# Handling the expert loop's first rows among the last attention pair's steps

**Profile.** How to read it: one execution, slowest core, us unless ns; L and a number is a source line. 1 busy time by engine, 2 the same in 40 slices (tenths; PEclk the granted TensorE clock), 3 DMA queues, 4 the chain that set the end, 5 groups by cost and what they waited for, 6 DMA issues and landing times.

```text
span 421.4 us, 8624 instructions
## 1 busy us (share of the span) xinstructions
PE 366.0 (87%) x2263; PEld 307.2 (73%) x2264; DVE 261.3 (62%) x831; ACT 186.3 (44%) x537; POOL 242.6 (58%) x211
## 2 busy tenths in 40 slices
PE   0599996979998999699537999999999999999991
PEld 0483475757875777378326999999999999999891
DVE  4888245998626999999607555555555555555540
ACT  1541236635411454223454555555555555555541
POOL 3501556565654445982429866666656666665664
PEclk9999998989999999799759999999999999999997
DMA  8991212122128933129731677767667676676644
GB/s 268 340 318 31 76 64 89 64 76 77 64 100 262 264 107 102 50 62 261 209 103 47 109 118 107 114 108 111 114 105 116 105 111 114 102 121 104 86 51 50
DMA packets 49015, 51.40 MB, mean 122 GB/s; under 512 B 5472, under 2 KB 46048, under 8 KB 48992
## 3 DMA queue, kind: packets, MB, share of 16 engines
q0 software_dynamic: 14640, 19.34, 27.6%
q1 hardware_dynamic: 34352, 31.78, 27.0%
HBM read 29.67 MB, written 21.43 MB: 121 GB/s over the span
## 4 chain that ended last, share of the span: by engine, by line
PE 68%; DVE 18%; issue 5%; ACT 4%; DMA 2%; SPq 1%; POOLq 0%; DVEq 0%; ACTq 0%
PE bank L1264 57%; PE bank L1630 4%; PE bank L1648 4%; DVE pr L1210 2%; DMA x_all<-in_L_attn_x 1%; DVE q L1050 1%; DVE q L1047 1%; ACT x_all L671 1%; DVE l L1074 1%; DVE idx L1252 1%; DMA out_rows<-y,idx 1%; ACT wgu_hi L722 1%; DVE pr L1190 1%; ACT lex L739 1%; DVE xr L1217 1%
## 5 line engine op out<-in xcount | busy, mean ns | idle before, releaser
L649 POOL DMA_INDIRECT out_rows<-y,idx x79 | 121.9, 1543 | 64.3 <-ACT y L833 46.1
L627 POOL DMA_INDIRECT xn_by_expert<-x_all,slot_i x64 | 66.3, 1036 | 20.4 <-issue 15.7
L1248 DVE SCALAR_TENSOR_TENSOR act<-bank,xg,sg 128x224 f32<-128x224 f32 x79 | 35.6, 450 | 59.5 <-ACT sg L820 59.5
L1264 PE MATMUL bank<-wgu_hi,xh 128*128 x158 | 65.3, 413 | 4.3 <-issue 2.3
L1264 PE MATMUL bank<-wgu_lo,xh 128*128 x158 | 58.6, 371 | 0.0
L1264 PE MATMUL bank<-wgu_hi,xl 128*128 x158 | 58.1, 368 | 0.0
L1243 DVE TENSOR_TENSOR xl<-bank,xh 128x256 fp32r<-128x256 f32 x79 | 33.5, 424 | 36.5 <-ACT xh L811 36.5
L820 ACT ACTIVATE sg<-bank 128x224 f32<-128x224 f32 x79 | 28.2, 357 | 62.4 <-PE bank L1264 62.4
L1264 PE MATMUL bank<-wdn_hi,ah 112*128 x158 | 51.3, 325 | 0.8 <-issue 0.4
L1264 PE MATMUL bank<-wdn_hi,al 112*128 x158 | 44.5, 282 | 0.0
L1264 PE MATMUL bank<-wdn_lo,ah 112*128 x158 | 44.2, 280 | 0.0
(11 more groups left out here) (237 smaller groups left out, 772.1 us busy)
## 6 DMA issues: line engine op xcount, KB each, us to landing
xg<-xn_by_expert SPq DMA_DIRECT2D x79, 129.0 KB, 2.5
wgu<-in_L_ffn_gate_proj SPq DMA_DIRECT2D x16, 224.0 KB, 6.5
wgu<-in_L_ffn_up_proj SPq DMA_DIRECT2D x16, 224.0 KB, 7.0
wdn<-in_L_ffn_down_proj SPq DMA_DIRECT2D x16, 224.0 KB, 7.5
x_all<-in_L_attn_x SPq DMA_DIRECT2D x8, 256.0 KB, 4.7
xr<-in_L_attn_x SPq DMA_DIRECT2D x16, 128.0 KB, 2.4
out_rows<-xr SPq DMA_DIRECT2D x16, 128.0 KB, 1.8
out_rows<-y,idx POOLq DMA_INDIRECT x79, 3.8
```

The source lines that it names most:

```text
L627: gp.indirect_dma_start(xs_d, bass.IndirectOffsetOnAxis(slot_i[:, z, r:r + 1], 0), x_all[:, z, :], None).then_inc(xs_in[q], DMA)
L649: gp.indirect_dma_start(out_rows, bass.IndirectOffsetOnAxis(idx[r % RING][:, 0:1], 0), ysb[r % 4][:, :], None, compute_op=ALU.add).then_in ...
L1248: nc.vector.scalar_tensor_tensor(av[t.par][:, :], bank[2 + t.par][:, I:2 * I], xg[t.slot][:, D + 1:D + 2], sg[t.par][:, :], ALU.mult, ALU. ...
L1264: return nc.tensor.matmul(o, lhsT, rhs, start=start, stop=stop)
```

**Old kernel.**

| what | value |
|---|---|
| median of 3 runs | 425.91 us |
| profiled execution | 423.49 us, span 421.4 us |
| TensorE busy | 366.0 us (87%) |
| VectorE busy | 261.3 us (62%) |
| ScalarE busy | 186.3 us (44%) |
| GpSimd busy | 242.6 us (58%) |
| mean granted clock of TensorE | 0.957 |

**Computes.**

```python
xn = _layernorm(x, axis=-1)
x = x + attn(xn, ...) + ffn(xn, ...)
# attn: 16 query heads, 4 key heads; the first 896 keys are pooled in blocks of 64, the last 128 are kept
scores = (q_sem @ k_sem2 + q_geo @ k_geo2) / sqrt(32) * exp(logit_scale)
probs = softmax(where(mask, scores, NEG_INF));  out = (probs @ v2) @ Wo
# ffn: 16 experts, width 224, the best 4 of each token
top_w, top_idx = top_k(softmax(xn @ router_w.T + expert_bias), 4);  top_w /= sum(top_w)
out_e = (silu(xn @ gate_proj[e]) * (xn @ up_proj[e])) @ down_proj[e]
out = sum over the 4 chosen experts of top_w * out_e
```

**Change tried.** The last pair's transposes, copies, products and sums move from between attention and loop into step j = -1 of the loop; TensorE writes them to other PSUM banks. The sync engine issues the first eight tile fetches before the last two pairs' sums are stored, and the last pair's residual is loaded into a buffer of its own, which lies where the high part of expert 15's down weights will be. The weights of experts 10 to 12 and 13 to 15 are loaded one pair earlier, the casts of 10 and 11 move to the pair before the last, that of 12 to the last. Experts 13 to 15 are split in steps 1 to 6 of the loop, by ScalarE (high) and VectorE (low); GpSimd now splits experts 4 to 12. The tile's index is made by a tensor_scalar in place of a tensor_tensor.

```diff
+LATE = ((4, 5), (6, 7), (8, 9), (10, 11), (12,), (13, 14, 15))
...
+        r_last = Region(wdn_h_at + (E - 1) * WDN * 4, NB * D * 4)
...
-        SPLITS = ((), (4, 5), (6, 7), (8, 9), (), (), (10, 11), (12, 13, 14, 15))
+        SPLITS = ((), (4, 5), (6, 7), (8, 9), (), (10, 11), (12,))
+        IN_LOOP = 13
...
+        def residual(u, i):
+            return xr_last[u] if i == REMOTE - 1 else xr[u][i % 2]
+        def turned_bank(u, t):
+            return bank[u + 6 if t.last else u]
...
# sync engine
-            for i in range(REMOTE):
-                if i == REMOTE - 3:
+            for i in range(REMOTE - 2):
+                if i == REMOTE - 4:
                     for q in range(GROUPS):
                         sp.wait_ge(xs_in[q], K * GT * DMA)
-                    for n in range(3, (E - EARLY) // 2):
-                        load_pair(n)
+                    load_late(3)
+                    load_late(4)
+                if i == REMOTE - 3:
+                    load_late(5)
                 store_sum(i)
-                if i + 2 < REMOTE:
-                    load_residual(i + 2)
+                load_residual(i + 2)
...
             for j in range(RING):
                 load_task(j, j)
+            for i in range(REMOTE - 2, REMOTE):
+                store_sum(i)
...
# GpSimd
-            with gp.Fori(ON_DVE, E) as e:
+            with gp.Fori(ON_DVE, IN_LOOP) as e:
                 split_low(e)
...
# ScalarE
+            def split_late(k):
+                for n, ks in enumerate(LATE):
+                    if k == ks[0]:
+                        act.wait_ge(w_late[n], len(ks) * 3 * DMA)
+                split_high(k)
...
             pairs(attention_act)
...
-            for u in range(NB):
-                p_keep(u, Pair(0, REMOTE - 1))
...
                 if j.counts is None and j.r == -1:
-                    for k in SPLITS[REMOTE]:
-                        act.wait_ge(w_late[(k - EARLY) // 2], 6 * DMA)
-                        split_high(k)
+                    for u in range(NB):
+                        p_keep(u, Pair(0, REMOTE - 1))
...
+                if j.counts is None and j.r in (1, 3, 5):
+                    split_late(IN_LOOP + j.r // 2)
...
# VectorE
             pairs(attention)
-            for u in range(NB):
-                attended(u, Pair(0, REMOTE - 1))
...
+                if j.counts is None and j.r == -1:
+                    for u in range(NB):
+                        attended(u, Pair(0, REMOTE - 1))
...
-                    nc.vector.tensor_tensor(idx[t.slot][:, :], xg[t.slot][:, D:D + 1], trash[:, ds(t.number, 1)], ALU.max).then_inc(idx_ready, 1)
+                    nc.vector.tensor_scalar(idx[t.slot][:, :], xg[t.slot][:, D:D + 1], trash[:, ds(t.number, 1)], None, ALU.max).then_inc(idx_ready, 1)
...
+                if j.counts is None and j.r in (2, 4, 6):
+                    k = IN_LOOP + j.r // 2 - 1
+                    dve.wait_ge(w_lo, k)
+                    split_low(k)
...
# TensorE
             pairs(attention_pe)
-            for u in range(NB):
-                p_turn(u, Pair(0, REMOTE - 1))
-            for u in range(NB):
-                attend(u, Pair(0, REMOTE - 1))
...
+                if j.counts is None and j.r == -1:
+                    for u in range(NB):
+                        p_turn(u, Pair(0, REMOTE - 1))
                 t = j + 1
                 if t.exists:
...
                     three(bank[2 + t.par][:, 0:2 * I], xh[t.par], xl[t.par], wgu_h, wgu_l, e, 2 * I).then_inc(gu_done, 1)
+                if j.counts is None and j.r == -1:
+                    for u in range(NB):
+                        attend(u, Pair(0, REMOTE - 1))
...
+            expert(Tile(0, 0))
+            for u in range(NB):
+                pe.wait_ge(c_out[u], REMOTE)
             steps(pe, step, (NS - 3) // ROUND, carry)
```

More of the change, by code:

```diff
@@ L143, in build @@
         wgu = Region(wgu_at, E * WGU * 4).take("wgu", [P, E * WGU])
+        wdn_h_at = r_exp.at
         wdn_h = r_exp.take("wdn_hi", [IH, E * WDN], F32R)
@@ L176, in build @@
         xr = [[wl.take(f"xr{u}_{p}", [P, D]) for p in range(2)] for u in range(NB)]
+        xr_last = [r_last.take(f"xr_last{u}", [P, D]) for u in range(NB)]
         qrT = [wl.take(f"qrT{u}", [P, HKV, P]) for u in range(NB)]
@@ L313, in build @@
         keys_turned, keys_kept = sem("keys_turned"), sem("keys_kept")
-        w_early, w_late, w_hi, w_lo = sem("w_early"), several("w_late", (E - EARLY) // 2), sem("w_hi"), sem("w_lo")
+        w_early, w_late, w_hi, w_lo = sem("w_early"), several("w_late", len(LATE)), sem("w_hi"), sem("w_lo")
         soft_in, soft_out, chosen_ready, ranked = sem("soft_in"), sem("soft_out"), sem("chosen_ready"), sem("ranked")
@@ L383, in attended_bank @@
         def attended_bank(u, t):
-            return bank[u + 4 if t.counts is None and t.off == REMOTE - 1 else u]
+            return bank[u + 4 if t.last else u]
+        def residual(u, i):
+            return xr_last[u] if i == REMOTE - 1 else xr[u][i % 2]
+        def turned_bank(u, t):
+            return bank[u + 6 if t.last else u]
         class Counts(dict):
@@ L418, in first, with last @@
                 return self.counts is None and self.off == 0
+            @property
+            def last(self):
+                return self.counts is None and self.off == REMOTE - 1
             def more(self, k):
@@ L533, in load_residual @@
                 for u in range(NB):
-                    if i:
+                    if 0 < i < REMOTE - 1:
                         sp.wait_ge(c_stored[u], i * DMA)
-                    sp.dma_start(xr[u][i % 2][:, :], rows(x_rows, u * TB + i)).then_inc(xr_in[i % 2][u], DMA)
+                    sp.dma_start(residual(u, i)[:, :], rows(x_rows, u * TB + i)).then_inc(xr_in[i % 2][u], DMA)
             def store_sum(i):
@@ L540, in store_sum, with load_late @@
                     sp.wait_ge(c_out[u], i + 2)
[L541 to L545, removed]
+                    sp.dma_start(rows(out_rows, u * TB + i), residual(u, i)[:, :]).then_inc(c_stored[u], DMA)
+            def load_late(i):
+                for k in LATE[i]:
+                    load_expert(sp, k, w_late[i])
             load_residual(0)
@@ L553, in _ @@
                 sp.wait_ge(scattered[s], DMA)
-            load_pair(0)
+            load_late(0)
             load_residual(1)
-            load_pair(1)
-            load_pair(2)
-            for i in range(REMOTE):
-                if i == REMOTE - 3:
+            load_late(1)
+            load_late(2)
+            for i in range(REMOTE - 2):
+                if i == REMOTE - 4:
                     for q in range(GROUPS):
                         sp.wait_ge(xs_in[q], K * GT * DMA)
-                    for n in range(3, (E - EARLY) // 2):
-                        load_pair(n)
+                    load_late(3)
+                    load_late(4)
+                if i == REMOTE - 3:
+                    load_late(5)
                 store_sum(i)
-                if i + 2 < REMOTE:
-                    load_residual(i + 2)
+                load_residual(i + 2)
             def load_task(j, s):
@@ L779, in p_keep @@
                 act.wait_ge(c_pt[u], t.count(1))
-                nc.scalar.copy(prT[u][0:HALF, 0, :], bank[u][0:HALF, D:D + P])
-                nc.scalar.copy(prT[u][:, 1, :], bank[u][0:HALF + 1, D + P:2 * D]).then_inc(c_pT[u], 1)
+                nc.scalar.copy(prT[u][0:HALF, 0, :], turned_bank(u, t)[0:HALF, D:D + P])
+                nc.scalar.copy(prT[u][:, 1, :], turned_bank(u, t)[0:HALF + 1, D + P:2 * D]).then_inc(c_pT[u], 1)
+            def split_late(k):
[3 more added lines that the diff above has]
+                split_high(k)
             def attention_act(t):
@@ L788, in attention_act @@
                 for k in high[:1]:
-                    act.wait_ge(w_late[(k - EARLY) // 2], 6 * DMA)
-                    split_high(k)
+                    split_late(k)
                 if not t.first:
@@ L1216, in attended @@
                 dve.wait_ge(xr_in[par][u], (t.number // 2 + 1) * DMA)
-                nc.vector.tensor_tensor(xr[u][par][:, :], attended_bank(u, t)[:, 0:D], xr[u][par][:, :], ALU.add).then_inc(c_out[u], 1)
+                of = residual(u, t.number)[:, :]
+                nc.vector.tensor_tensor(of, attended_bank(u, t)[:, 0:D], of, ALU.add).then_inc(c_out[u], 1)
             def attention(t):
@@ L1550, in p_turn @@
                 pe.wait_ge(c_p[u], t.count(1))
-                nc.tensor.transpose(bank[u][0:HALF, D:D + P], pr[u][:, 0:HALF], ident)
-                nc.tensor.transpose(bank[u][0:HALF + 1, D + P:2 * D], pr[u][:, HALF:HK + 1], ident).then_inc(c_pt[u], 1)
+                nc.tensor.transpose(turned_bank(u, t)[0:HALF, D:D + P], pr[u][:, 0:HALF], ident)
+                nc.tensor.transpose(turned_bank(u, t)[0:HALF + 1, D + P:2 * D], pr[u][:, HALF:HK + 1], ident).then_inc(c_pt[u], 1)
             def attend(u, t):
```

**Estimate beforehand.** From 228 us on the loop was taken as bound by TensorE. First down-projection 11.5 us earlier, less 0.5 us for GpSimd and about 1 us for loop splits, gives a 10 us gain: 415.9 us, between 411.0 and 420.0.

**Effect.** Faster: a run takes 2.7% less time than it did.

The changed kernel takes 414.28 us (median of 4 runs, 412.53 to 414.97) against 425.68 us (424.54 to 426.09): a ratio of 0.973, 95% interval 0.9694 to 0.9766, or 11.4 us. The profiled execution took 414.26 us with a span of 412.5 us. The profiled execution of before (423.49 us) was 2.2 us shorter than the median of its kernel, so the two spans, 421.4 and 412.5 us, differ by 8.9 us only.

What follows compares the result with a forecast made beforehand.

Steps and rivals of the forecast that it cites:

- The early fetch: Before the loop: first rows fetched once the last scores are done (about 199 us), so they are there before 206.
- The hand-over at full clock: From 206.6 us: first gate/up, two attend products and two shortened steps take about 6.3 us at full clock.
- The allowances on top: In the hand-over: 2 us added for the low clock, about 1 us for ScalarE's wait on the last store.
- GpSimd beside the last pairs: Last attention pairs: GpSimd splits one more expert there, the last pair's share shrinks from two to one; 0.5 us net charged.
- The splits in the loop: Loop steps: three splits each on VectorE and ScalarE, 1.5 us slightly overfilling a 2.4 us step; about 1 us in all.
- The rival outcome: GpSimd's splits stretch both last pairs, loop splits stall TensorE a whole step each: 428.5 us; chance of slower 0.04.

**Why the prediction was right, and which of its terms were not.**

**The main cause.** The stretch from the last pair's scaled probabilities to the loop's eighth down-projection shrank from 39.43 to 27.10 us, 12.3 us, against 11.4 us by the medians. The gain lies in the hand-over, from the end of that scaling to the copy of the first down-projection, which took 22.75 us before and 8.78 after; the seven steps behind it lost 1.6. Before, the hand-over was a chain of waits in which TensorE had 13.15 us of work; after the change TensorE is busy in all of it. Of the 14.0 us, 9.6 are idle time of TensorE, and 4.4 go with the clock: nearly as many matmuls (49 and 48) ran at a mean of 0.65 before and 0.86 after. Behind the store and the fetch, the chain of before ran through ScalarE's casts of experts 12 to 15 and twice through the index of one column, which VectorE made beside GpSimd's low parts (3.6 us together):

```profile
216.63 0.84 ACT wgu_hi L722
...
221.54 0.52 ACT wdn_hi L723
...
222.80 2.17 DVE idx L1252
...
225.66 1.45 DVE idx L1252
```

Two parts of the change share the gain. Order: with the last pair and the fetch back in their old places and the splits still spread, the kernel took 422.88 us, 8.3 us more than the change with edited waits (414.6 us; some waits take their counts through a register operation, as in all these runs); the stretch grew by 7.8 us, 4.5 of which the early fetch alone wins back. Splits: that same kernel was 3.0 us faster than before (interval 1.7 to 4.7 us), with a stretch shorter by 4.7 us; and the whole change with only the splits of experts 13 to 15 put into one block took 420.89 us, 6.3 us more than with spread splits. There TensorE stood idle for 4.37 us behind ScalarE's casts. Neither part alone is the gain. The old form of the index was never put back alone, so what its new form is worth, beside taking the low parts off GpSimd, is not shown.

**The forecast time** was 415.9 us, 411 to 420; measured 414.28. The direction, the range and the mechanism (TensorE's full rate begins earlier) held. That the sum came within 1.6 us is in part a balance of errors: the hand-over gained 2.5 us more than counted and GpSimd's charge of 0.5 us wasn't needed, while the first steps cost 0.6 us more than charged and the rest of the loop 0.5 us that no term held. The index on the chain was not in the prediction's account of the hand-over before.

**The early fetch** was to be issued when the last scores are done, near 199 us, so that the rows are there before 206. The last scores ended at 203.26 us and the fetch was issued at 204.34. TensorE's second pair of row transposes still waited 0.44 us for its rows, until 208.05, and the last pair was scaled by 208.66, 2.8 us later than in the profile before. The step held, but with half a microsecond to spare and not with several.

**The hand-over at full clock.** The prediction put the first gate/up, the last products and two shortened steps at 6.3 us. In the run with the casts of experts 13 to 15 in one block, where the clock stayed at 1.00 through these steps, the first gate/up began at 208.71 and the down-projection at 215.03, 6.3 us later, and 6.93 us after the scaling's end (208.10). That term was right.

**The allowances on top were too large.** 2 us were added for the low clock and 1 us for ScalarE's wait on the last store. The changed kernel needed 7.78 us from scaling to down-projection (208.66 to 216.44), so the low clock cost at most 0.85 us beside 6.93: it was granted 0.50 in 206 to 210 and 0.90 in 210 to 216. TensorE had been at work on the first rows since 207.35, before the scaling ended; before the change it stood idle for them and was at 0.50 from 206 to 218. ScalarE's wait for the store was 0.6 us and stopped no matmul. The two trade places: in two runs that left splits of experts 13 to 15 out, the clock was 1.00 from the first gate/up on, the hand-over 0.6 us shorter than in the change with edited waits, ScalarE's wait 1.29 us, and the first step 0.4 us longer. These allowances are most of why the hand-over came out 14.0 us shorter by copies (22.75 to 8.78) where 11.5 us had been counted.

**GpSimd beside the last pairs** was charged 0.5 us net. It cost nothing that shows: from the first sum of the local block to the end of the last pair's scaling it was 86.9 us before (118.97 to 205.85) and 86.0 us after (122.63 to 208.66), and 87.2 in the change with edited waits. The scaling of the last pair fell from 2.67 to 0.69 us, and other instructions of VectorE took the wait instead: the subtraction of the maxima at 201.33 took 1.76 us beside GpSimd's split, and 0.39 us for the other half of the same pair. The Trainium skill's page "SBUF — State Buffer", section "SBUF: two separate sides", says that VectorE and GpSimd share a pair of ports as an exclusive lock, held for a whole instruction. The trace agrees: before the change the index of one column, a tensor_tensor, started at 222.72 beside two of GpSimd's subtractions in a row, took 2.25 us and ended at 224.97, where the second subtraction ended too (224.95); without one it took 0.15 us.

**The splits in the loop** were charged 1 us. The first seven steps grew by 1.6 us (16.68 to 18.32): intervals of 2.71 to 2.83 us stand among those of 2.4. With no splits in the steps the six steps behind the first took 14.29 us, as before the change (14.30), with ScalarE's casts alone 15.35 and with both parts 15.90: 1.6 us in all, 1.1 for ScalarE's part and 0.55 for VectorE's. The mis-sized point: "overfills a 2.4 us step slightly" compares busy time with the step, but each cast stands in a queue between two works that TensorE needs. ScalarE's and VectorE's timelines of the kernel after:

```profile
217.44 0.37 ACT L854 COPY y<-bank 128x256 f32<-128x256 f32 x1 [0.32 <-PE bank L1292]
217.71 0.95 ACT L743 CAST wgu_hi<-wgu 128x896 fp32r<-128x896 f32 x1
218.55 0.62 ACT L744 CAST wdn_hi<-wdn 112x512 fp32r<-112x512 f32 x1
...
219.07 0.37 ACT L834 CAST xh<-bank 128x256 fp32r<-128x256 f32 x1
...
219.47 0.42 DVE L1264 TENSOR_TENSOR xl<-bank,xh 128x256 fp32r<-128x256 f32 x1 [1.68 <-ACT xh L834]
...
220.19 0.47 PE L1292 MATMUL bank<-wgu_hi,xh 128*128 x1 [0.19 <-issue]
```

The casts start only when the copy at 217.44 is made, so the next tile's cast, its remainder and its gate/up come late by what is left of them: ScalarE was idle before, and busy just then.

**The rival outcome**, a pair stretched as by the 5.22 us scaling seen at 170 us before and a whole step lost for each split, didn't come: the corresponding scaling took 1.90 us after, and four of the six steps with a split lost 0.3 to 0.5 us each, the other two under 0.1.

**What stays open.** The rest of the loop, from the eighth copy to the last, is 0.5 us longer than before (167.74 to 168.25), in the run without splits as well (168.14); no run shows why. The profile of before reaches the first sum of the local block at 118.97 us, that of the changed kernel at 122.63 and those of its six variants between 121.7 and 123.2, in code that the change doesn't touch. The execution profiled before was faster than all timed ones of its kernel, and the medians (11.4 us) fit an unchanged early part (12.3 us less 0.5 by the stretches), so it may be a lucky execution; that the change slows this part isn't excluded. By stretch the spread splits and what goes with them are worth 4.7 us and by medians 3.0 us, whose interval ends at 4.7.

**What to carry to other kernels.**

At the border of two phases, list what each queue holds between the last work of one and the first full step of the other; a fetch behind a store, or a batch of casts behind a first tile, delayed the whole loop here and left TensorE idle for 9.6 of 22.75 us. Start the next phase's pipeline before the last step of the old one, and let the old one's rest be its filler: fetch and filler were worth 4.5 and 3.3 us of the stretch here (1.9 of the 3.3 were clock), and putting off the batch, with what went with it, 4.7 us. Look at where spread work stands in its queue, and not only at busy time: six pieces of 1.4 to 1.6 us in steps of 2.4 us, each just ahead of the next tile's first instruction, cost about 0.3 us apiece here.

**What was not expected of the hardware.**

The form of a tiny instruction decided whether it waited for GpSimd. The index's tensor_tensor took 2.25 and 1.52 us beside GpSimd's subtractions and 0.15 us without them. In the run with the casts in one block and the low parts on GpSimd, the same index as a tensor_scalar with one column as its scalar took 0.20 us at 220.59, in the middle of a GpSimd subtraction (220.47 to 222.59). By the same section of the Trainium skill's page "SBUF — State Buffer", an operation of VectorE with two SBUF inputs waits for a GpSimd operation that reads SBUF; this trace agrees for the tensor_tensor, and the scalar operand escaped here. The timeline of the kernel before:

```profile
222.72 2.25 DVE L1252 TENSOR_TENSOR idx<-xg,trash_row 128x1 int32<-128x1 f32 x1
...
233.19 0.15 DVE L1252 TENSOR_TENSOR idx<-xg,trash_row 128x1 int32<-128x1 f32 x1
```

The low clock also came at different places in kernels that differ little: the last pair's eight product matmuls took 3.62 and 3.78 us in two profiles and 1.90 to 2.00 us in the six others, so up to two microseconds of a hand-over read from a single profile can be clock.
